# Moving the edge scores beside the second typed layer, the zeroing beside the gathers, and the first scattered quad ahead of the last softmax groups

## The edit

Edge scores: the second typed layer now loads the edge features by quad into three slots beside its own work, multiplies them with `Wc` held as the weights (one matmul of 512 columns for a quad, 8 rows out), ScalarE adds the bias and stores the rows to DRAM in two DMAs. The attention layer loads them by softmax group and adds them in TensorE with an identity matmul, in place of the constant row that held the bias. Zeroing: 85 smaller DMAs on SyncE's queue, one for each quad of the gather sweep from the fourth on; GpSimd waits for them before the first scatter. Order: the slots of the last softmax groups now begin in the scatter sweep; the first quad is weighed before them, and the row numbers of the messages are written six quads ahead.

```diff
-ZERO_PIECES = 25
+ZERO_PIECES = 85
+ZERO_ROWS = BLOCKS * SRC_TILES // ZERO_PIECES
...
-            @block.scalar
-            def _(act):
-                rows = g.messages.rearrange("(n p t) m -> n p t m", n=ZERO_PIECES, t=SRC_TILES)
-                for n in range(ZERO_PIECES):
-                    act.dma_start(rows[n], spread(g.zeros[:], 1, SRC_TILES)).then_inc(g.cleared, 16)
...
+EDGE_SLOTS = 3
+EDGES_AHEAD = 1
+def edge_chunks(half, before=0):
+    done = lambda u: 0 if u < 0 else min(QUADS, (u + 1) // 4 if u < QUADS else QUADS // 4 + 3 * (u + 1 - QUADS) // 4)
+    return range(done(half - 1 - before), done(half))
...
+                def score_edges(c):
+                    pe.wait_ge(edges_in[c % EDGE_SLOTS], 16 * (c // EDGE_SLOTS + 1))
+                    wait(pe, edge_kept, c - 1)
+                    t_.matmul((node_a, node_b)[c % 2][0:HEADS1, :], g.wc[:], edges[:, c % EDGE_SLOTS], start=True, stop=True)\
+                        .then_inc(edge_summed, 1)
...
+                        if not tables and j % 2:
+                            for c in edge_chunks(2 * n + j // 2):
+                                score_edges(c)
...
+                def keep_edges(c):
+                    act.wait_ge(edge_summed, c + 1)
+                    wait(act, rows_out[c % 2], 32 * (c // 2))
+                    s.activation(edge_row[:, c % 2], (node_a, node_b)[c % 2][0:HEADS1, :], ACT.Identity, bias=g.bc[:]).then_inc(edge_kept, 1)
+                    act.wait_ge(edge_kept, c + 1)
+                    for h in range(HALVES):
+                        act.dma_start(g.tile_rows[h, c * QUAD:(c + 1) * QUAD].rearrange("t h e -> h t e"),
+                                      edge_row[h * HEADS0:(h + 1) * HEADS0, c % 2].rearrange("p (t e) -> p t e", e=P))\
+                            .then_inc(rows_out[c % 2], 16)
...
+                        for half in range(2):
+                            for c in edge_chunks(2 * (seq + EDGES_AHEAD) + half, 2 * EDGES_AHEAD if seq == 0 and half == 0 else 0):
+                                wait(sp, edge_summed, c - EDGE_SLOTS + 1)
+                                sp.dma_start(edges[:, c % EDGE_SLOTS], g.ins["edge_attr"][:, c * QUAD * P:(c + 1) * QUAD * P])\
+                                    .then_inc(edges_in[c % EDGE_SLOTS], 16)
...
-SEND_FROM = 4 * (QUADS + 1)
+SEND_FROM = 4 * QUADS
...
-                pool.wait_ge(g.cleared, 16 * ZERO_PIECES)
+                pool.wait_ge(cleared, 16 * ZERO_PIECES)
...
-                    if seq < QUADS:
-                        wait(sp, edged, seq - EDGE_SLOTS + 1)
-                        width = len(tiles_of(q)) * P
-                        sp.dma_start(edges[:, seq % EDGE_SLOTS, 0:width], g.ins["edge_attr"][:, q * QUAD * P:q * QUAD * P + width])\
-                            .then_inc(edges_in[seq % EDGE_SLOTS], 16)
+                    for k, grp in enumerate(GROUPS_OF):
+                        if seq == max(place(grp.lo // QUAD) - 2, 0):
+                            wait(sp, turned_s, HALVES * (k - BIASES + 1))
+                            for h in range(HALVES):
+                                rows = g.tile_rows[h, grp.lo:grp.hi + 1].rearrange("t h e -> (t h) e")
+                                sp.dma_start(bias[0:grp.rows, k % BIASES, h, :], rows).then_inc(bias_in[k % BIASES], 16)
+                    if 3 <= seq < 3 + ZERO_PIECES:
+                        at = slice((seq - 3) * ZERO_ROWS, (seq - 2) * ZERO_ROWS)
+                        sp.dma_start(to_clear[:, at, :], spread(g.zeros[:], 1, ZERO_ROWS)).then_inc(cleared, 16)
...
-                def score_edges(n, q):
-                    pe.wait_ge(edges_in[n % EDGE_SLOTS], 16 * (n // EDGE_SLOTS + 1))
-                    wait(pe, summed, n - 1)
-                    for t in tiles_of(q):
-                        at = t % QUAD
-                        mm = t_.matmul(vals[n % 2][:, 0, at * HEADS1:(at + 1) * HEADS1], edges[:, n % EDGE_SLOTS, at * P:(at + 1) * P], g.wc[:],
-                                       start=True, stop=True)
-                    mm.then_inc(edged, 1)
...
-                        t_.matmul(soft[h][0:R, 0:P], head_row[:, h * P:h * P + R], head_row[:, HALVES * P:(HALVES + 1) * P],
-                                  start=False, stop=True).then_inc(turned_s, 1)
+                        t_.matmul(soft[h][0:R, 0:P], g.ident[0:R, 0:R], bias[0:R, k % BIASES, h, :], start=False, stop=True)\
+                            .then_inc(turned_s, 1)
...
-                for m in range(QUADS + 1):
-                    side(SEND_FROM + 4 * m)
-                    if m:
-                        weigh(m - 1)
-                    side(SEND_FROM + 4 * m + 1)
+                for m in range(QUADS):
+                    weigh(m)
+                    if m == 0:
+                        reduce(0)
+                    side(SEND_FROM + 4 * m)
```

More of the change, by code:

```diff
@@ L786, in _ @@
                 sp.wait_ge(loaded, 16 * len(weights))
-                sp.wait_ge(g.cleared, 16 * ZERO_PIECES)
             @block.vector
@@ L1915, in stream_layer @@
             left = g.shift[:, 0:D].rearrange("p (a d) -> p a d", a=1)
+        else:
+            edges = g.wtyped[:, 0:EDGE_SLOTS * QUAD * P].rearrange("p (s e) -> p s e", s=EDGE_SLOTS)
+            edge_row = g.wtyped[0:HEADS1, EDGE_SLOTS * QUAD * P:(EDGE_SLOTS + 2) * QUAD * P].rearrange("p (s e) -> p s e", s=2)
         near_rows = [p.ps(f"near_rows{h}", [P, QUAD, P]) for h in range(2)]
@@ L1932, in stream_layer @@
             p.sem(n) for n in ("masked", "turned_x", "kept_x", "projected", "kept_kvq", "related", "tab_ready", "tab_sent"))
+        edges_in, rows_out = [p.sem(f"edges_in{j}") for j in range(EDGE_SLOTS)], [p.sem(f"rows_out{j}") for j in range(2)]
+        edge_summed, edge_kept = p.sem("edge_summed"), p.sem("edge_kept")
         chain, ready, parted = p.sem("chain"), p.sem("ready"), p.sem("parted")
@@ L2301, in _ @@
                         side(4 * n + j)
+                        if not tables and j % 2:
+                            for c in edge_chunks(2 * n + j // 2):
+                                keep_edges(c)
                 for u in range(4 * (QUADS + 1), last_slot + 1):
@@ L2305, in _ @@
                     act.wait_ge(tab_sent, BLOCKS * 16)
+                else:
+                    for j in range(2):
+                        act.wait_ge(rows_out[j], 32 * (QUADS // 2))
             @block.sync
@@ L2335 @@
 SHEETS = 3
-EDGE_SLOTS = 3
+BIASES = 4
 OH_LATE = 2
@@ L2426, in attention @@
         probs = room(spare, 2 * MOST * HEADS1).rearrange("p (k t h) -> p k t h", k=2, h=HEADS1)
-        reduced = room(spare, 2 * QUAD * HEADS1).rearrange("p (a t h) -> p a t h", a=2, h=HEADS1)
         key_sum = room(spare, KEY_TILES)
@@ L2430, in attention @@
         spare, used = flat(g.rec[:]), [0]
-        edges = room(spare, EDGE_SLOTS * QUAD * P).rearrange("p (s e) -> p s e", s=EDGE_SLOTS)
+        bias = room(spare, BIASES * HALVES * P).rearrange("p (k h e) -> p k h e", k=BIASES, h=HALVES)
         spare, used = g.dst[:], [0]
@@ L2435, in attention @@
         scale = g.shift[:, P:2 * P]
-        head_row = g.steprow[0:1, 0:(HALVES + 1) * P]
         carry = p.sb("carry", [P, HALVES, 2])
@@ L2450, in attention @@
         scattered = [p.sem(f"scattered{s}") for s in range(MSG_SLOTS)]
-        edges_in = [p.sem(f"edges_in{j}") for j in range(EDGE_SLOTS)]
-        expanded, edged, scored, summed, ready, chain, begun = (
-            p.sem(n) for n in ("expanded", "edged", "scored", "summed", "ready", "chain", "begun"))
+        bias_in = [p.sem(f"bias_in{j}") for j in range(BIASES)]
+        expanded, scored, summed, ready, chain, begun, cleared = (
+            p.sem(n) for n in ("expanded", "scored", "summed", "ready", "chain", "begun", "cleared"))
         turned_s, ended, picked, carried, returned, lowered, raised, turned_p, kept_p, parted, added, divided = (
@@ L2495, in _ @@
                 sp.dma_start(starts[:], g.starts.rearrange("o g -> (o g)").partition_broadcast(KEY_CHUNKS)).then_inc(begun, 16)
-                sp.dma_start(head_row, g.ins["b_heads"]).then_inc(begun, 16)
+                to_clear = g.messages.rearrange("(p t) m -> p t m", p=P)
                 for seq in range(2 * QUADS):
@@ L2561, in stage @@
                         wait(pe, kept_p, j - HALVES + 1)
+                        pe.wait_ge(bias_in[k % BIASES], 16 * HALVES * (k // BIASES + 1))
                         t_.matmul(soft[h][0:R, 0:P], score[:, h, grp.lo:grp.hi + 1, :].rearrange("p t h -> p (t h)"), scale,
                                   start=True, stop=False)
-                        t_.matmul(soft[h][0:R, 0:P], head_row[:, h * P:h * P + R], head_row[:, HALVES * P:(HALVES + 1) * P],
-                                  start=False, stop=True).then_inc(turned_s, 1)
+                        t_.matmul(soft[h][0:R, 0:P], g.ident[0:R, 0:R], bias[0:R, k % BIASES, h, :], start=False, stop=True)\
+                            .then_inc(turned_s, 1)
```

(39 more changed lines are left out.)

## The program it belongs to

```python
q = (x_norm @ Wq + bq).reshape(num_nodes, NH, HD)          # NH 8, HD 16
k = (x_norm @ Wk + bk).reshape(num_nodes, NH, HD)
v = (x_norm @ Wv + bv).reshape(num_nodes, NH, HD)
scores = einsum('ehd,ehd->eh', q[src], k[tgt]) / sqrt(HD)
scores = scores + (curv @ Wc + bc)                          # curv: edges x 128, Wc: 128 x 8
p = exp(scores - segment_max(scores, tgt)[tgt])
probs = p / segment_sum(p, tgt)[tgt]
messages = (probs[:, :, None] * v[tgt]).reshape(edges, -1)
out = zeros_like(x).at[src].add(messages)
x = x + out @ Wo + bo                                       # then layer norm, feed-forward
```

## Where the time went without the edit

| what | before |
|---|---|
| profiled execution, its span | 3012.04 us, 3010.3 us |
| busy: TensorE, VectorE, ScalarE, GpSimd | 1945.0, 1654.2, 704.0, 1532.5 us |
| issue of the zeroing DMAs (1,122 KB each) on ScalarE's queue | from 25.33 us, 134.93 us |
| last gather of the second typed layer issued | 1584.24 us |
| gathers of the last attention layer issued | 1728.8 to 2255.6 us |
| first scatter issued | 2298.63 us |
| edge features times `Wc` in the attention layer | 782 matmuls of 128x8 |
| loads of edge features (256 KB each), all in the attention layer | 97 |

### Its profile

The page is one execution under the profiler, slowest core; times in us unless marked ns, Lnnn a source line. Parts: engine busy times, 40 slices in busy tenths (PEclk is TensorE's granted clock), DMA queues, the critical chain, the costliest instruction groups (busy, mean ns, idle before and its releaser), DMA issues. The chain is left out here.

```text
span 3010.3 us, 44054 instructions
## 1 busy us (share of the span) xinstructions
PE 1945.0 (65%) x15066; PEld 1662.6 (55%) x15067; DVE 1654.2 (55%) x4357; ACT 704.0 (23%) x1681; POOL 1532.5 (51%) x1569
## 2 busy tenths in 40 slices
PE   0014977888877756787752388888886554442587
PEld 0003756677766646776651278877775433321487
DVE  1065557667767736777657756766665222221454
ACT  0021325656544324443321000000000000000122
POOL 0000047556566547777770077766673777777000
PEclk9998978999888757887775655555555555555799
DMA  9921346555555445655551055544552333222343
GB/s 235 200 47 47 157 168 191 172 168 181 163 171 156 125 126 179 198 171 176 166 153 45 23 185 175 182 140 154 152 162 83 99 96 92 86 83 66 142 166 106
DMA packets 250227, 420.46 MB, mean 140 GB/s; under 512 B 41525, under 2 KB 170483, under 8 KB 246291
## 3 DMA queue, kind: packets, MB, share of 16 engines
q1 hardware_dynamic: 127444, 209.06, 21.0%
q0 software_dynamic: 62560, 154.65, 17.8%
q10 hardware_dynamic: 60000, 53.93, 8.1%
HBM read 283.71 MB, written 133.77 MB: 139 GB/s over the span
## 5 line engine op out<-in xcount | busy, mean ns | idle before, releaser
L1948 POOL DMA_INDIRECT stream_ring<-rel_tab,rel_idx x391 | 403.5, 1032 | 629.7 <-POOLq L278 409.3
L2471 POOL DMA_INDIRECT attend_ring<-q_tab,src_idx x391 | 370.8, 948 | 300.5 <-POOLq L278 143.6
L1948 POOL DMA_INDIRECT stream_ring<-next_tab,rel_idx x391 | 381.8, 977 | 169.6 <-issue 116.4
L2482 POOL DMA_INDIRECT messages<-attend_ring,pos x391 | 376.1, 962 | 161.2 <-issue 118.2
L1969 PE MATMUL stream_near_rows<-q_parts_window,stream_oht 128*128 128x128 bf16 x3294 | 326.6, 243 | 44.4 <-DVE layer_weights L2091 29.8
L2526 PE MATMUL attend_vals<-v_parts_w,attend_oht 128*128 128x128 bf16 x1647 | 183.7, 301 | 236.4 <-DVE attend_ring L2682 234.9
L2526 PEld LDWEIGHTS attend_vals<-v_parts_w,attend_oht 128*128 128x128 bf16 x1647 | 161.0, 139 | 285.2 <-issue 283.4
L1969 PEld LDWEIGHTS stream_near_rows<-q_parts_window,stream_oht 128*128 128x128 bf16 x3294 | 264.5, 111 | 75.7 <-issue 50.7
L2682 DVE TENSOR_TENSOR attend_ring<-attend_vals,probs_w 128x512 f32<-128x512 f32 (+1 forms) x98 | 67.6, 690 | 355.0 <-DMA messages<-attend_ring,pos 352.6
L2526 PE MATMUL attend_near_rows<-q_parts_window,attend_oht 128*128 128x128 bf16 x1647 | 215.5, 303 | 2.6 <-DVE pos L2675 1.5
L2007 PE MATMUL stream_sums<-stream_ring,layer_weights 128*128 128x132 f32 x1152 | 196.2, 319 | 13.8 <-DVE stream_ring L2142 10.9
(11 more groups left out here) (339 smaller groups left out, 3772.3 us busy)
## 6 DMA issues: line engine op xcount, KB each, us to landing
messages<-zeros ACTq DMA_DIRECT2D x25, 1122.0 KB, 18.5
finish_msgs<-messages SPq DMA_DIRECT2D x25, 1122.0 KB
rec<-edge_attr SPq DMA_DIRECT2D x97, 256.0 KB
rel_tab<-tab_tab SPq DMA_DIRECT2D x25, 768.0 KB
next_tab<-layer_weights ACTq DMA_DIRECT2D x25, 768.0 KB
attend_oht<-by_node_marks SPq DMA_DIRECT2D x40, 256.0 KB
attend_oht<-by_node_marks SPq DMA_DIRECT2D x76, 128.0 KB
stream_ring<-rel_tab,rel_idx POOLq DMA_INDIRECT x391
```

Source lines behind the costliest of these rows:

```text
L1948: nc.gpsimd.indirect_dma_start(out=ring[:, at_ring(t), 0:2 * D], out_offset=None, in_=tab_in, in_offset=bass.IndirectOffsetOnAxis(ap=g.rel ...
L2471: nc.gpsimd.indirect_dma_start(out=ring[:, at_ring(t), :], out_offset=None, in_=g.q_tab, in_offset=bass.IndirectOffsetOnAxis(ap=g.src_idx[ ...
L2482: nc.gpsimd.indirect_dma_start(out=g.messages, out_offset=bass.IndirectOffsetOnAxis(ap=g.pos[:, t:t + 1], axis=0), in_=sent[:, slot, t % Q ...
```

## Measured

The kernel now needs 2.6% more time.

The kernel takes 3094.05 us after the change (median of four runs, 3092.82 to 3094.78), against 3015.57 us before on the same chip: a ratio of 1.0262, 95% interval 1.0244 to 1.028. The forecast was 2846 us. The profiled execution has a span of 3091.1 us.

A forecast was written before the change was run, and what follows sets the result against it. Each stage had its own limit: zeroing on ScalarE's queue at the start, GpSimd in the attention layer's gathers and the second typed layer. 3012 - 132 (start) - 34 (gathers) - 12 (first scatter) + 12 (typed layer) = 2846 us, range 2805 to 2890.

The forecast's parts named there:

- TensorE is almost full: I allow 12 us of delay: Second typed layer, paced by GpSimd: added feature matmuls take 105 us for 98, some 24 us a window; 12 us slower.
- The rival for the slower side: Long matmuls at the lower clock, 224 us, none hidden, and no gain in the gathers: 3104 us; chance of slower 0.03.
- The start: Before the typed layers: without the zeroing DMAs on ScalarE's queue, for which VectorE idles, about 132 us go.
- The attention layer's gathers: GpSimd is the floor there; taking four feature matmuls a quad off TensorE and one add off VectorE gives 34 us back.
- The first scatter: GpSimd idles 42.11 us before it; last softmax groups no longer stand in front: 12 us less, last gathers still scored.
- as short waits: Some of the 12 us gained before the first scatter returns as short waits for the next quads; no size given.

## Afterwards

### Why the prediction was wrong

The forecast was 2846 us; the kernel took 3094 us, slower than the 3015.57 us before.

**What slowed it.** In the second typed layer, where the loads of edge features were added, SyncE issues its loads in program order. For each quad it first loads features for the next quad, and such a load waits until TensorE has used up one of three slots; behind it stand the quad's marks by node (the 0/1 matrix that TensorE's expansion of node rows to edges reads), which are needed at once. In the later half of the layer, with 1.5 feature loads a quad, the slot is that of the features three loads back, and it comes free only when the quad before is nearly done. So the marks, which the kernel before could load two quads early, were issued when TensorE had run out of work, and it waited out their landing: issue at 1497.02 us, start at 1500.86 us, 4.25 us idle, 176.7 us in all for 8.9 before. With TensorE's sums late, GpSimd waited 223.3 us for places in its ring, for 2.4 before, and issued 32 gathers in 75 us in place of 60. The stage, from its first gather to the attention layer's, went from 644.3 to 923.0 us. With the marks issued ahead of the features, and nothing else changed, it took 736.1 us and the kernel 2906.46 us (the kernel before: 3002.70 on that chip); with five slots for the features and the order as changed, 725.9 and 2891.83 us. So 187 to 197 of the 279 us go with this wait. Without it the change is a gain; with it, a loss of about 80 us.

The Trainium skill, page "DMA: Bandwidth & Descriptors", section "Anatomy of one DMA — SWDGE (gpsimd) path", says that DMA engines do not wait on semaphores and that any such wait happens on the issuing sequencer before dispatch. That section is on GpSimd's path; on SyncE's queue the trace agrees: SyncE stood 430.0 us in all before feature loads, and the marks' issue stands 0.38 us behind that of a feature load which had waited, with the 16 DMA engines at 0.43 in that window.

**The step that failed** is "TensorE is almost full: I allow 12 us of delay" for this layer. It was a sum of busy times, and the list of what the change adds held matmuls and their 24 us a window, but not the new waits of SyncE's queue, which were put at nothing. The duration in it was near: the matmul for one quad's features, two instructions in the trace, takes 1.02 us at 1495.58 us, for 1.07 us forecast. That was in part luck: the 276 ns it was scaled from is the length of one of the two instructions of a shorter matmul, and such instructions overlap (eight take 1.12 us at 1494.53 us), so that one length happens to be near the time of a pair. Over the stage, with some at the lower clock (1.87 us at 1480.80 us), the 98 came to 135.40 us of busy time, for 105 forecast. The conclusion failed twice over. First, the loads coupled to the marks, 187 to 197 us. Second, the work: with the wait gone the stage still took 82 to 92 us more than before. With five slots and 8 of the 512 columns the stage took 685.1 us, so 40.8 us went with the columns (more at an equal clock, for the granted clock fell from 0.82 to 0.74 with them, and the rest of TensorE's work took 35.7 us longer). The other 40.8 us were not taken apart; GpSimd waits 22 us more for ring places than before, and the time behind the last gather is 18 us longer, with ScalarE's activations, its stores and the loads themselves left as candidates. Nor do the parts simply add: while the wait stood, the same cut in columns gave 91.4 us. Twelve us were too few by far, even without the wait.

**The rival for the slower side** named long matmuls at the lower clock, none hidden, 224 us, and no gain in the attention layer's gathers. The time it gave, 3104 us, is near the measured one by luck: the matmuls took 135.40 us, the gathers did gain, and the loss had another reason. With the matmuls cut to 8 columns and all else kept, the kernel took 3003.51 us and TensorE still waited 177.3 us for marks.

**The start** was right. Taking the zeroing from ScalarE's queue was to save about 132 us; VectorE's next step came at 27.88 us for 161.36 us, 133.5 us earlier, and the first gather of the second typed layer 136.6 us earlier. (The 134.93 us from 25.33 us on are 23 of the 25 zeroing DMAs; the first begins at 22.49 us, and all 25 take 137.77 us.)

**The attention layer's gathers** were right: 34 us forecast, 36.8 measured (526.8 to 490.0 us). TensorE's busy time in a window fell from 61.27 to 46.41 us of 75, GpSimd issued 61 tiles for 51, and its wait for scored quads went from 44.6 to 1.8 us. With the zeroing in it the share of the DMA engines rose from 0.49 to 0.74 there, and GpSimd kept its pace; VectorE, which before never waited for gathered rows in this sweep, now did so for 49.4 us.

**The first scatter** was under-sized: 12 us forecast, 35.5 measured. GpSimd's idle time before it fell from 42.11 to 6.61 us. I had left in the time to score the last gathers, as it was before. From the last gather to VectorE's last scoring step it was 28.5 us before (2255.6 to 2284.1) and 4.8 after (2360.9 to 2365.7), and from there to the first scatter 14.5 and 2.7. So the term that was sized, what follows the scoring, fell by 11.8 us, near the 12; the one that was put at nothing fell by 23.7. With TensorE relieved VectorE waited for its expansions 7.1 us in the sweep, for 63.6 before; whether that or the new order ended the scoring sooner was not tried apart. Of what was to be returned "as short waits", the scatters show 8.1 us.

### What to carry to other kernels

A load that waits for a buffer is a wait for all loads behind it on that engine's queue: when a new stream is put into one, count for each slot which step of the consumer frees it, and compare that with the time by which the next load in the queue has to leave. Put loads that the critical engine needs now ahead of those that may wait, or give the new stream slots enough that its waits end earlier. Where every engine and the DMA engines are emptier than before and the stage is longer, look at the waits of the issuing queue, not at busy time.

### What the runs showed of the hardware that was not expected

With less for TensorE to do in the attention layer's gathers, the granted clock did not fall. Over the whole of them it was 0.51 before, with TensorE busy 451.97 of 526.80 us, and 0.57 after, with 289.85 of 490.00 us:

```profile
1728.80:2255.60 526.80, 451.97 (x3349) 404.29 (x3349) 348.43 (x1074) 23.68 (x109) 369.93 (x391) 0.51 0.54 164
...
1870.90:2360.90 490.00, 289.85 (x2710) 243.82 (x2710) 341.50 (x1020) 24.95 (x115) 371.04 (x391) 0.57 0.71 190
```

Both lie nearer the lower level of 1.2 GHz than that of 2.4. What had gone from the engine were above all four matmuls of 8 columns a quad, each behind a weight load of 128 x 128. In the second typed layer it went the other way: with five slots the granted clock was 0.82 while the feature matmuls had 512 columns and 0.74 when they had 8, and TensorE's other instructions, the same in number, took 369.2 and then 404.9 us.
